# Vision tower with class token, two images per core: the first image's feed-forward as one block inside the second attention, and the rest of the back part in other slots

## The chip, the cores and the metric

One Trainium2 chip, all eight cores, each with two of the sixteen images and a full copy of the weights; no core talks to another. The time of an execution is that of the slowest core, in microseconds on the device. A core has five engines with a queue of instructions each, which wait for one another through semaphores: TensorE (PE in the rows; PEld is its weight load), VectorE (DVE), ScalarE (ACT), GpSimd (POOL) and SyncE (SP), which issues most DMAs. TensorE writes into eight PSUM banks of 128 x 512 floats, here `bank0` to `bank7`.

## The reference

Per image: a token embedding from x of 512 x 256 x 4, a class token put in front (513 rows of 256), one causal latent attention block with 16 heads, and a feed-forward block with ternary weights.

```python
h = einsum('bhid,oi,od->bho', x, weighted_sum, weight)            # 512 tokens x 256
h = concatenate([broadcast(cls_tok), h], axis=1)
h = h + attention(layernorm(h))      # c_kv = x W_kv_down; k, v from c_kv; rotary part of 32; W_o
h = h + ffn(layernorm(h))

def ternary_linear(x, w):
    alpha = mean(abs(w))
    w_t = sign(w) * (abs(w) > 0.5 * alpha)
    rms = sqrt(sum(x * x)) / sqrt(d)
    return (x / (rms + 1e-8)) @ w_t.T
def ffn(x):                          # 256 -> 1024 -> 256
    return ternary_linear(gelu(ternary_linear(x, w_up)), w_down)
```

## The kernel before, in words

The 512 tokens of an image are four tiles of 128 rows, taken as two pairs (`p` = 0, 1). Products run in the fp32r format; operands that need more precision are split into a high half, copied by ScalarE, and a low half, the remainder, made by VectorE (`low`, line 1103). The class token's row is the same for all images and is carried along as one row of 256 (`row`).

The program is written out engine by engine; what each engine does, in which order, follows from one table, `parts` (line 299). It has four parts: the front of image 0 (embedding, projections); attention of image 0 beside the front of image 1; attention of image 1 beside the back of image 0; and the back of image 1 with both feed-forwards. A part with an attention runs in steps, one per head and five more at the end (`LAG` = 4), and each step has three slots, so that slot n lies in step n // 3. In a step TensorE makes the scores of one head in three pieces (`scores`, lines 1539 and 1543), VectorE takes their row maxima (line 1299), and four steps later TensorE makes the transposed scores (lines 1572 and 1576), ScalarE the exponentials (line 919) and GpSimd the mask (line 772). Every fourth step the values of four heads are summed (line 1590), every second one the shifts of two heads become rows (line 1553).

At the end of each slot every engine runs the fillers that the table names there by a letter, one chunk each:

- `b` and `B`: back part of image 0, pair 0 and 1, six chunks each; `d` and `D` the same for image 1. Chunks: normalise the attended rows of two tiles (line 1717 on TensorE transposes them, lines 1324 to 1331 on VectorE; GpSimd's line 858 makes the part of the class token first); fT1, their transposes and halves (lines 1524, 895, 1103); y, the product with W_o, added to `h`, with its moments (1504, 1341 to 1347); the norm (GpSimd's power, line 758, then 1353 to 1356 and 1113); fT2, transposes and halves again.
- `g` and `e`: feed-forward of image 0 and 1, eleven chunks. Eight units of up product (four matmul pairs into one bank, line 1504), Gelu and square on ScalarE (1005, 1010), split on VectorE (1375, 1103), sum of the squares on GpSimd (882, 886), and two units later the down product (line 1765). Once per pair TensorE sums the squares over the partitions (`sum_squares`), and VectorE's `final` (1394 to 1398) scales and adds.
- `t`: the class token's row through its norm and feed-forward, five chunks; `u`: making the ternary weights.

What runs where in PSUM is planned ahead: scores take banks 0, 1 and 6 in turn, transposed scores 2 and 3, the sum over values 7, and fillers beside an attention 4 and 5; in the last part fillers take any of 0 to 5. A unit waits until the reader before has emptied its bank.

The feed-forward's rings (`g_sb`, `g_sq`) lie in `probs_room`, the room of the exponentials, so it can only run when the attention is over. `g_acc` is one tile, `prod`. The tables that this change touches:

```python
        B_SLOTS = [[15, 18, 21, 27, 38, 41], [15, 23, 25, 33, 45, 50]]
        SCHEDULE_3 = "tgDgtdgDgdggdDtgdgDdgDgdteDeegeeeteeeee"
```

The first is the slots of `b` and `B` in the second attention, the second the order of chunks in the last part.

## Time and profile before

| | before |
|---|---|
| median of 3 runs | 269.18 us (268.51 to 270.96) |
| the profiled execution's own time | 270.62 us |
| its span, slowest core (core 0) | 268.7 us (all cores 261.9 to 268.7) |
| TensorE busy | 243.2 us, 91% |
| VectorE busy | 180.4 us, 67% |
| ScalarE busy | 115.5 us, 43% |
| GpSimd busy | 79.7 us, 30% |
| mean granted TensorE clock, core 0 | 0.948 |

The span is the time from a core's first to its last instruction; 1.9 us of the execution lie around it. Busy time of TensorE counts a matmul from its issue to its modelled end, so that neighbours overlap; a stretch with TensorE busy throughout is one in which its queue did not run dry. In rows of the timeline "x8" is the number of instructions merged into the row, and what stands in brackets is idle time just before the row and the engine that ended it. TensorE's granted clock is 1.00 at 2.4 GHz and 0.50 at 1.2 GHz.

### The profile page before, as it was taken

Reading aid. Unit: us, or ns where it says so; the run is one execution under the profiler, and the core shown is the slowest. Engines: PE = TensorE matmul, PEld = TensorE weight load, DVE = VectorE, ACT = ScalarE, POOL = GpSimd, SP = SyncE. Lnnn points to the kernel's source line nnn. Section 1 sums busy time; section 2 is a strip of 40 time slices with the busy share of each in tenths; the row PEclk is TensorE's granted clock in tenths of the full one; section 3 lists DMA queues with packets and bytes.
Section 4 is the critical chain, followed back from the end, with each engine's and each line's share of the span. In section 5 each row is a group of like instructions: output and inputs, shape, how many; then the busy total and the mean of one; then the engine's idle time right before and its main releaser. Section 6 shows DMA issues by size and latency. Waiting matters only on the chain.

```text
span 268.7 us, 4939 instructions; the slowest of 8 cores (261.9 to 268.7 us)
## 1 busy us (share of the span) xinstructions
PE 243.2 (91%) x1822; PEld 193.9 (72%) x1822; DVE 180.4 (67%) x451; ACT 115.5 (43%) x217; POOL 79.7 (30%) x128
## 2 busy tenths in 40 slices
PE   8589599989899999999998999999988869979793
PEld 8489466789677667677675768857564769979693
DVE  0495836458976859456688977758322798988882
ACT  1074421332353455356453545446572633306430
POOL 0424110002112157122186312232222543264441
PEclk9979959999999999999999999999986988999986
DMA  6898025999932538873244220220000000000031
GB/s 88 182 314 227 14 64 193 190 215 192 249 140 59 153 142 263 167 208 85 65 101 97 59 62 2 61 59 0 2 0 0 2 0 4 0 0 2 0 119 39
DMA packets 14253, 25.65 MB, mean 95 GB/s; under 512 B 2067, under 2 KB 5526, under 8 KB 14230
## 3 DMA queue, kind: packets, MB, share of 16 engines
q1 hardware_dynamic: 13462, 23.78, 34.4%
q10 hardware_dynamic: 768, 1.56, 3.5%
q8 instruction: 14, 0.23, 0.4%
q14 instruction: 9, 0.07, 0.1%
HBM read 14.85 MB, written 7.34 MB: 83 GB/s over the span
## 4 chain that ended last, share of the span: by engine, by line
PE 63%; DVE 14%; issue 6%; ACT 5%; DMA 5%; POOL 4%; ACTq 1%; POOLq 0%; SPq 0%; DVEq 0%
PE bank L1504 16%; PE bank L1572 9%; PE bank L1590 8%; PE bank L1539 7%; PE bank L1576 7%; PE bank L1553 5%; DMA x_in<-in_x 5%; PE bank L1810 4%; PE bank L1543 3%; PE bank L1765 2%; DVE row_max L1299 2%; DVE qk L1375 2%; PE bank L1524 2%; DVE qk L1103 2%; ACTq L898 1%
## 5 line engine op out<-in xcount | busy, mean ns | idle before, releaser
L1299 DVE TENSOR_REDUCE row_max<-bank 128x1 f32<-128x384 f32 (+3 forms) x128 | 57.7, 484 | 15.4 <-PE bank L1543 14.4
L919 ACT ACTIVATE probs_room<-bank 128x512 f32<-128x512 f32 (+1 forms) x96 | 48.4, 525 | 43.0 <-PE bank L1576 42.6
L1572 PE MATMUL bank<-q_stack,k_stack 80*128 80x512 f32 (+3 forms) x128 | 47.9, 387 | 1.0 <-ACT probs_room L919 1.0
L772 POOL TENSOR_SCALAR_AFFINE_SELECT probs_room<-probs_room 128x256 f32<-128x256 f32 x64 | 25.1, 415 | 79.0 <-ACT probs_room L919 79.0
L1539 PE MATMUL bank<-k_stack,q_stack 80*128 80x384 f32 (+3 forms) x128 | 38.2, 341 | 1.7 <-DVE row_max L1299 1.0
L1572 PEld LDWEIGHTS bank<-q_stack,k_stack 80*128 80x128 f32 x128 | 25.4, 199 | 3.4 <-issue 1.6
L1539 PEld LDWEIGHTS bank<-k_stack,q_stack 80*128 80x128 f32 x128 | 22.1, 190 | 7.8 <-issue 4.8
L1765 PE MATMUL bank<-down_T,qk 128*128 128x256 f32 x128 | 19.4, 297 | 5.1 <-DVE qk L1103 5.1
L1543 PE MATMUL bank<-causal_b,ident_b 128*128 128x128 bf16 (+1 forms) x96 | 23.9, 249 | 0.0
L1590 PE MATMUL bank<-probs_room,v 128*32 128x512 f32 (+3 forms) x256 | 20.6, 466 | 2.2 <-POOL probs_room L772 2.2
L1765 PEld LDWEIGHTS bank<-down_T,qk 128*128 128x128 f32 x128 | 17.3, 202 | 5.9 <-DVE qk L1103 5.9
L1576 PE MATMUL bank<-tok_hi 66*128 66x512 f32 (+1 forms) x64 | 20.8, 331 | 0.0
L1576 PE MATMUL bank<-q_cross,k_cross 66*128 66x512 f32 (+1 forms) x64 | 20.7, 323 | 0.0
L1590 PEld LDWEIGHTS bank<-probs_room,v 128*32 128x32 f32 x256 | 8.2, 116 | 14.6 <-issue 13.4
L1005 ACT ACTIVATE probs_room<-bank 128x512 f32<-128x512 f32 x16 | 9.5, 593 | 19.3 <-PE bank L1504 12.3
L1553 PE MATMUL bank<-const,shift 128*2 128x128 f32 x128 | 16.6, 272 | 0.0
L1543 PEld LDWEIGHTS bank<-causal_b,ident_b 128*128 128x128 bf16 x96 | 9.3, 97 | 9.8 <-issue 5.1
L1553 PEld LDWEIGHTS bank<-const,shift 128*2 128x2 f32 x128 | 9.5, 84 | 6.8 <-issue 2.9
L1810 PE MATMUL bank<-tok_hi,xT_hi 128*128 128x256 f32 x48 | 8.7, 305 | 6.2 <-ACT xT_hi L895 6.2
L825 POOL TENSOR_SCALAR probs_room<-x_in,const 128x512 uint8<-128x512 f32 x8 | 12.5, 1561 | 4.3 <-DVE const L1226 3.7
L1103 DVE TENSOR_TENSOR qk<-probs_room,qk 128x512 fp32r<-128x512 f32 x16 | 13.1, 817 | 0.5
L1375 DVE CAST qk<-probs_room 128x512 fp32r<-128x512 f32 x16 | 9.8, 614 | 5.3 <-ACT probs_room L1005 5.0
(199 smaller groups left out, 489.0 us busy)
## 6 DMA issues: line engine op xcount, KB each, us to landing
qk_scratch<-qk SPq DMA_DIRECT2D x8, 512.0 KB, 4.8
x_in<-in_x SPq DMA_DIRECT2D x12, 256.0 KB, 7.7
q_stack<-qk_scratch SPq DMA_DIRECT2D x16, 192.0 KB, 3.5
k_stack<-qk_scratch SPq DMA_DIRECT2D x16, 192.0 KB, 4.0
qk_scratch<-qk SPq DMA_DIRECT2D x8, 256.0 KB, 5.0
probs_room<-in_x SPq DMA_DIRECT2D x4, 256.0 KB, 9.6
x_in<-in_L_ffn_w_up SPq DMA_DIRECT2D x1, 1024.0 KB, 11.0
x_in<-in_L_ffn_w_down SPq DMA_DIRECT2D x1, 1024.0 KB, 6.6
```

The source lines that it names most:

```text
L772: ins = nc.gpsimd.affine_select(pair, pair, [[0, 2], [1, P]], ALU.is_ge, 0.0, base=0, channel_multiplier=-1)
L919: nc.scalar.activation(probs_T[:, at % P_RING, 512 * u:512 * u + n], of("sT", *head, u)[:, 0:n], ACT.Exp, scale=SCALE).then_inc(drained[ba ...
L1299: last = nc.vector.reduce_max(row_max[:, hd % 2, i:i + 1], of("s", k, hd, u)[:, c:c + P * (i + 1)], AX_X)
L1504: last = nc.tensor.matmul(dst, lhsT, rhs, start=n == 0, stop=n == len(pairs) - 1)
L1539: nc.tensor.matmul(dst[:, c:c + n], q_stack[0:ROWS, slot, i * P:i * P + P], k_stack[0:ROWS, slot, 0:n], start=i == tiles[0], stop=False, s ...
L1543: last = nc.tensor.matmul(dst[:, c:c + P * len(tiles)], ident_b[:, :], causal_b[:, :].unsqueeze(1).broadcast_to([P, len(tiles), P]), start ...
L1553: last = nc.tensor.matmul(dst[2 * DR:CROSS, i * P:i * P + P], shift[:, i, 2 * m:2 * m + 2].bitcast(F32), ident, start=True, stop=True)
L1572: nc.tensor.matmul(dst[:, c:c + n], k_stack[0:ROWS, slot, keys], q_stack[0:ROWS, slot, j * P:T], start=j == tiles[0], stop=False, skip_gro ...
L1576: last = nc.tensor.matmul(dst[:, c:c + n], k_cross[image][0:CROSS, hd % 2, keys], q_cross[image][0:CROSS, hd // 2 % 2, j * P:T], start=Fal ...
L1590: last = nc.tensor.matmul(bank[7][OW * n:OW * n + OW, j * P:T], v[:, image, j, hd * VW:hd * VW + OW], probs_T[:, slot, 512 * u + c:512 * u ...
L1765: last = nc.tensor.matmul(dst[:, i * D:i * D + D], data[:, m % G_RING, at_col:at_col + P], down_T[:, 2 * n + j, :], start=n + j + i + c == ...
L1810: last = nc.tensor.matmul(dst[:, i * D:i * D + D], xT(data, k, u)[:, at_col:at_col + P], w[:, 2 * n + j, :], start=n + j + i + c == 0, sto ...
```

## The change

The feed-forward of image 0 (`g`) leaves the last part and is put into the second attention, all chunks but the last in slot 33 (step 11), with the fourth chunk of the class row between the second and the third; the last chunk stands in slot 35. The class row (`t`, now seven chunks) goes to slots 14, 17, 20, 33, 36, 39 and 42. The back part of image 0 moves to slots 15 to 31. The last part keeps `d`, `D` and `e`. The feed-forward of image 0 gets rooms outside `probs_room` (spare columns of `x_in`, and `xn_next`), a sum of squares per pair, and for its up products and sums of squares the score banks 0, 1 and 6. VectorE's moments of the class row and its wait for GpSimd's power are in separate chunks. In `ffn` the sums of squares and the power stand one chunk later. The diff, without places that only rename:

```diff
-        g_sq = probs_room[:, g_first:g_first + RING * T].rearrange("p (s n) -> p s n", n=T)
-        g_sb = probs_room[:, g_first + RING * T:g_first + 2 * RING * T].rearrange("p (s n) -> p s n", n=T)
+        stage = probs_room[:, stage_first:stage_first + 2 * RING * T].rearrange("p (s n) -> p s n", n=T)
...
+        spare = x_flat[:, TT * D:TT * D + RING * T].rearrange("p (s n) -> p s n", n=T)
...
+        g_sb = [spare, stage[:, RING:2 * RING]]
+        g_sq = [halves_of(xn_next), stage[:, 0:RING]]
+        g_acc = [(prod, halves_of(xn)[:, 1]), (prod, spare[:, 0])]
...
-        F_CHUNKS, B_CHUNKS, G_CHUNKS = PAIRS * XU + 13 + S0_PIECES, 2 + 4, PAIRS * GU + 3
-        W_CHUNKS, C_CHUNKS, U_CHUNKS, T_CHUNKS = 4, 7, WEIGHTS * (ABS_STEPS + TERNARY_STEPS + 2), 5
+        F_CHUNKS, B_CHUNKS, G_CHUNKS = PAIRS * XU + 13 + S0_PIECES, 2 + 4, PAIRS * GU + 4
+        W_CHUNKS, C_CHUNKS, U_CHUNKS, T_CHUNKS = 4, 7, WEIGHTS * (ABS_STEPS + TERNARY_STEPS + 2), 7
+        SS_AT = (GU + 2, PAIRS * GU + 1)
...
-        B_SLOTS = [[15, 18, 21, 27, 38, 41], [15, 23, 25, 33, 45, 50]]
-        SCHEDULE_3 = "tgDgtdgDgdggdDtgdgDdgDgdteDeegeeeteeeee"
+        B_SLOTS = [[15, 17, 20, 23, 27, 30], [16, 18, 21, 24, 28, 31]]
+        T_SLOTS = [14, 17, 20, 36, 39, 42]
+        G_SLOT, G_LAST = 33, 35
+        SCHEDULE_3 = "ddDdDdDdDdDeeDeeeeeeeeee"
...
-            {"attend": 1, "back": 0, "schedule": slots_of(u=U_SLOTS[1], b=B_SLOTS[0], B=B_SLOTS[1])},
+            {"attend": 1, "back": 0, "schedule": slots_of(
+                u=U_SLOTS[1], b=B_SLOTS[0], B=B_SLOTS[1], t=T_SLOTS,
+                g=[G_SLOT] * 2 + [G_LAST])},
...
+        parts[2]["schedule"][G_SLOT] += "t" + "g" * (G_CHUNKS - 3)
...
+        def place_ffn_scores():
+
+            for m in range(G_CHUNKS):
+                if m < PAIRS * GU:
+                    place_in_turn(("g", 0, *divmod(m, GU)), SCORES)
+                if m in SS_AT:
+                    place_in_turn(("ss", 0, SS_AT.index(m)), SCORES)
...
+                if 3 * (step - H) == G_SLOT:
+                    place_ffn_scores()
```

TensorE in step 11 of the second attention, from the second piece of scores and transposed scores of step 10 to what follows the first piece of step 11. Before (`w_hi` and `w_lo` are W_o here, so that the last rows are y of pair 1; `tok_hi` is the room of the cross rows):

```order
L1572 MATMUL bank<-q_stack,k_stack 128x256
L1576 MATMUL bank<-tok_hi 128x256
L1539 MATMUL bank<-k_stack,q_stack 128x384
L1539 MATMUL bank<-k_stack,q_stack 128x128
L1543 MATMUL bank<-causal_b,ident_b 128x256
L1572 MATMUL bank<-q_stack,k_stack 128x512
L1576 MATMUL bank<-tok_hi 128x512
L1504 MATMUL bank<-w_hi,fT_hi 128x256 x2
L1504 MATMUL bank<-w_lo,fT_hi 128x256 x2
```

The same place in the changed kernel, its lines numbered anew (`tok_lo` is the room of the first image's halves fT2, `qk` that of the split activations; `up_T` and `down_T` are the ternary weights):

```order
L1607 MATMUL bank<-q_stack,k_stack 128x512
L1611 MATMUL bank<-tok_hi 128x512
L1539 MATMUL bank<-tok_lo,up_T 128x256 x16
L1539 MATMUL bank<-cls_x,up_T 128x2 x16
L1539 MATMUL bank<-tok_lo,up_T 128x256 x8
L1802 MATMUL bank<-down_T,qk 128x256 x8
...
L1539 MATMUL bank<-tok_lo,up_T 128x256 x8
L1802 MATMUL bank<-down_T,qk 128x256 x16
L1539 MATMUL bank<-const,xn 128x1 x4
L1802 MATMUL bank<-down_T,qk 128x256 x8
L1588 MATMUL bank<-const,shift 2x128 x4
```

Behind the first piece of step 11 stand now all 64 up and 64 down matmuls of the first image, with the class row's up product in between, ahead of the shift rows that stood behind y.

VectorE in steps 5 and 6 of the second attention. Before, between two heads' maxima stands at most one tile's normalisation:

```order
L1299 TENSOR_REDUCE row_max<-bank 128x1 x2
L1307 SCALAR_TENSOR_TENSOR shift<-row_max,neg_s 128x4
L1299 TENSOR_REDUCE row_max<-bank 128x1 x2
L1324 TENSOR_TENSOR denom<-bank,p 128x16
L1325 RECIPROCAL recip<-denom 128x16
L1328 TENSOR_TENSOR x_in<-bank,x_in 128x256
L1331 TENSOR_TENSOR xn<-x_in,recip 128x256
L1299 TENSOR_REDUCE row_max<-bank 128x1 x2
```

In the changed kernel, from the second half of step 5 to the first maximum of step 6:

```order
L1334 TENSOR_REDUCE row_max<-bank 128x1
L1342 SCALAR_TENSOR_TENSOR shift<-row_max,neg_s 128x4
L1359 TENSOR_TENSOR denom<-bank,p 128x16
L1360 RECIPROCAL recip<-denom 128x16
L1363 TENSOR_TENSOR x_in<-bank,x_in 128x256
L1366 TENSOR_TENSOR xn<-x_in,recip 128x256
L1175 TENSOR_TENSOR const<-const 1x1
L1176 TENSOR_SCALAR const<-const 1x1
L1177 RECIPROCAL const<-const 1x1
L1178 TENSOR_TENSOR const<-const 1x1
L1179 TENSOR_SCALAR row<-row,const 1x256
L1334 TENSOR_REDUCE row_max<-bank 128x1 x2
```

The class row's norm and a third normalisation of step 5 stand between the last maximum of one head and the first of the next.

TensorE behind the last sum over the values. Before, up products of the first image stand between the transposes of the attended rows (`oT`):

```order
L1590 MATMUL bank<-probs_room,v 32x128 x4
L1504 MATMUL bank<-tok_lo,up_T 128x256 x8
L1717 MATMUL bank<-const,oT 128x128 x4
L1504 MATMUL bank<-tok_lo,up_T 128x256 x8
L1504 MATMUL bank<-const,row 128x1 x2
L1717 MATMUL bank<-const,oT 128x128 x4
L1504 MATMUL bank<-tok_lo,up_T 128x256 x8
L1765 MATMUL bank<-down_T,qk 128x256 x8
```

In the changed kernel:

```order
L1625 MATMUL bank<-probs_room,v 32x128 x4
L1754 MATMUL bank<-const,oT 128x128 x12
L1559 MATMUL bank<-const,xn_next 128x128 x4
L1754 MATMUL bank<-const,oT 128x128 x4
L1539 MATMUL bank<-w_hi,fT_hi 128x256 x2
L1539 MATMUL bank<-w_lo,fT_hi 128x256 x2
```

Only the second image's back part is left there, and its first up product stands behind both y and the first transposes of fT2.

## Rows read from the trace of the kernel before

**Rows 1.** The page: busy time of each engine; the group of the row maxima

```profile
PE 243.2 (91%) x1822; PEld 193.9 (72%) x1822; DVE 180.4 (67%) x451; ACT 115.5 (43%) x217; POOL 79.7 (30%) x128
L1299 DVE TENSOR_REDUCE row_max<-bank 128x1 f32<-128x384 f32 (+3 forms) x128 | 57.7, 484 | 15.4 <-PE bank L1543 14.4
```

**Rows 2.** Stretches: length, busy us of PE, PEld, DVE, ACT, POOL, granted clock, DMA

```profile
145.27:169.54 24.27, 24.14 (x184) 17.88 (x183) 19.38 (x56) 12.44 (x25) 7.94 (x17) 1.00 0.20 48
169.54:189.56 20.02, 19.75 (x149) 13.82 (x148) 14.69 (x46) 10.85 (x22) 4.83 (x11) 1.00 0.10 23
189.56:206.81 17.25, 15.02 (x108) 8.64 (x109) 3.78 (x13) 7.67 (x17) 5.07 (x12) 0.80 0.00 1
...
206.81:264.20 57.39, 50.75 (x398) 48.60 (x394) 46.42 (x113) 23.40 (x39) 23.85 (x21) 0.94 0.05 15
```

**Rows 3.** Timeline (start, length), TensorE in steps 10 to 12 of the second attention

```profile
167.13 0.40 PE L1539 MATMUL bank<-k_stack,q_stack 80*128 80x384 f32 x2
...
169.54 0.40 PE L1539 MATMUL bank<-k_stack,q_stack 80*128 80x384 f32 x2
...
171.94 1.04 PE L1553 MATMUL bank<-const,shift 128*2 128x128 f32 x8
...
176.46 2.36 PE L1590 MATMUL bank<-probs_room,v 128*32 128x512 f32 x32
```

**Rows 4.** Timeline, TensorE in the last part: class row, up, down, y

```profile
225.97 1.93 PE L1504 MATMUL bank<-cls_x,up_T 128*128 128x2 f32 x16
...
231.16 1.12 PE L1504 MATMUL bank<-tok_lo,up_T 128*128 128x256 f32 x8
...
232.12 1.11 PE L1765 MATMUL bank<-down_T,qk 128*128 128x256 f32 x8
...
233.06 0.40 PE L1504 MATMUL bank<-w_hi,fT_hi 128*128 128x256 f32 x2
```

**Rows 5.** Timeline, links of the second image's back part

```profile
206.94 0.60 ACT L895 ACTIVATE oT<-bank 128x512 f32<-128x512 f32 x1 [5.21 <-PE bank L1590]
...
222.11 0.17 DVE L1324 TENSOR_TENSOR denom<-bank,p 128x16 f32<-128x16 f32 x1
...
232.57 0.68 DVE L1341 TENSOR_TENSOR h<-bank,h 128x512 f32<-128x512 f32 x1
...
234.68 1.13 POOL L758 TENSOR_TENSOR root<-base,const 128x4 f32<-128x4 f32 x1 [3.04 <-DVE base L1347]
...
237.50 0.15 DVE L1353 TENSOR_TENSOR col<-root 128x2 f32<-128x2 f32 x1
...
238.32 0.74 DVE L1113 TENSOR_SCALAR xn_next<-h,moments,col 128x256 f32<-128x256 f32 x2
...
240.68 0.69 DVE L1103 TENSOR_TENSOR fT_lo<-bank,fT_hi 128x512 fp32r<-128x512 f32 x1
```

**Rows 6.** Timeline, waits of TensorE in the last part, and VectorE's last row

```profile
219.90 2.00 PE L1765 MATMUL bank<-down_T,qk 128*128 128x256 f32 x8 [1.90 <-DVE qk L1103]
...
252.13 1.19 PE L1765 MATMUL bank<-down_T,qk 128*128 128x256 f32 x8 [1.45 <-DVE qk L1103]
...
265.02 0.88 DVE L1398 SCALAR_TENSOR_TENSOR xn_next<-bank,const,h 128x256 f32<-128x256 f32 x2
```

**Rows 7.** Timeline: a table load and the Gelu behind it; casts without and beside GpSimd

```profile
207.56 1.28 ACT L1005 ACT_TABLE_LOAD   x1
...
208.86 0.60 ACT L1005 ACTIVATE probs_room<-bank 128x512 f32<-128x512 f32 x1
...
223.49 0.43 DVE L1375 CAST qk<-probs_room 128x512 fp32r<-128x512 f32 x1
...
230.34 1.30 POOL L886 TENSOR_TENSOR prod<-prod,probs_room 128x512 f32<-128x512 f32 x1 [2.10 <-ACT probs_room L1010]
...
230.39 1.53 DVE L1375 CAST qk<-probs_room 128x512 fp32r<-128x512 f32 x1
```

**Rows 8.** The page: DMA issues, size of one, median us to landing

```profile
k_stack<-qk_scratch SPq DMA_DIRECT2D x16, 192.0 KB, 4.0
```

107 lines of the change are left out of this document (61 added, 46 removed).

## The prediction

> **What bounds the kernel now.** I read the page's busy shares first, then a table of stretches, then the rows inside them. TensorE is busy for 91% of the span and VectorE for 67% [rows 1], but shares mix stages. The table is cut at step 5 of the second attention, at step 11, at step 15's end, and at the end of the last sum over the values (206.81, T0 below) [rows 2]. In the first two stretches, 44.3 us, TensorE misses 0.4 us and runs at the full clock: this stage is TensorE's. An even step takes 2.41 us (167.13 to 169.54), an odd one 1.0 more for the shift rows, every fourth another 2.36 for the sum over the values, and the work of other parts that stands between comes on top in full [rows 3]. VectorE is not far behind, 19.4 of 24.3 us in the first stretch [rows 2]. The tail is different. In 57.4 us after T0 TensorE is idle for 6.6, VectorE is busy for 46.4, and the granted clock is 0.94 [rows 2]: TensorE waits 1.90 us for a split of VectorE and then needs 2.00 us for eight products that elsewhere take 1.11, and waits 1.45 us for another split [rows 4, 6].
>
> **What is moved, and its price on TensorE.** An up unit starts at 231.16, its neighbour down at 232.12, the next products at 233.06: 0.95 us for eight products, 0.12 each [rows 4]. The first image's feed-forward is eight up and eight down units, 16 x 0.95 = 15.2, and two sums of squares of eight passes, 1.9. The class token's row takes 1.93 for each of its two large sets [rows 4] and eight passes more at 0.12, in all 4.9. All this, 22.0 us, leaves a stretch where TensorE waits and enters one where it does not. The attention must get 22.0 us longer, less the 0.4 us it missed. The question is how much more, and whether the tail gives back as much.
>
> **Stalls that the attention gains.** (a) The back part of the first image now lies in slots 15 to 31 (steps 5 to 10); before it reached to slot 50. Into these six steps VectorE gets two norms (1.56 each, 237.50 to 239.06), two low halves of fT2 (0.69), one add with its moments (232.57 to GpSimd's start at 234.68, 2.1) [rows 5], and eight small operations of the class row with one of 0.42, about 2: 8.6 us in all, so 28.0 instead of 19.4. TensorE gets y of one pair (twelve products at 0.12, 1.4), two sets of transposes (0.5 each) and the row's columns (0.5), 2.9, and has 27.0. The load is uneven: steps 5 to 7 hold all four row normalisations (1.38 each, from 222.11 to the cast at 223.49) [rows 5, 7], both low halves of fT1, one add, the row's 2 us and three heads' maxima (57.7 us over 32 heads, 1.8 each [rows 1]), 16.4 us, against 14.2 of TensorE (two odd steps and an even one, 9.3, and 4.9 of the back part). TensorE is let ahead by three score banks, about a step. Nothing (the lead suffices) bounds the stall below; the excess of 2.2, and again as much because GpSimd's power for the row now stands ahead of the mask and of the products that VectorE's first normalisation needs, bounds it at 4.5. I take 2.0, near the excess. (b) In the block ScalarE must first finish an exponential and load the Gelu table, 1.28 [rows 7]; that lies under two up units and the row's set, 3.8 us. The first down needs bank 4, which the row's set has filled and VectorE empties only behind the second split: 0.7. In the middle TensorE has 1.9 us per unit, VectorE 0.43 + 0.69 and ScalarE 0.6 + 0.63, so TensorE sets the pace, with 2.8 us between an up and its down. At the end the last square, GpSimd's addition of 1.30 [rows 7] and the sum of squares stand in line behind two downs of 1.9: 0.9. Together 1.6, between 0.5 and 2.5. GpSimd's additions hold VectorE: a cast next to one took 1.53 instead of 0.43 [rows 7]. The six in the block are covered by the 2.8 us; without that cover they cost up to 6 x 1.1. (c) Behind the block the exponential table must come back, 1.28, after the copy of the shift rows; the pairs of banks let TensorE run one piece ahead, so 0.5 remains (0 to 1.3). SyncE's order is the same; its last stack load now waits for a piece behind the block, lands in 4.0 [rows 8] and has steps 12 and 13, over 8 us, before it is used: nothing. Sum: 22.0 - 0.4 + 2.0 + 1.6 + 0.5 = 25.7 us more between step 5 and T0.
>
> By the Trainium skill (ScalarE: Activation LUTs, What ACT_TABLE_LOAD costs) every switch to another set is 1.28 us of load and 1.38 us of drain, and functions of one set should be grouped, which speaks against two more switches. The trace shows 1.28 from 207.56 on and the Gelu starting right behind it, at 208.86 [rows 7]. With 2.66 the opening and the restart would cost some 1.9 us more and the sum below would be 275.7.
>
> **The tail, worked anew.** From T0 it holds only the second image's back part and block. Copy of the last sum 0.13 behind T0, 0.60 [rows 5], transposes: 1.55. Three normalisations on VectorE end at 2.9, 4.3 and 5.7 (the products of GpSimd that they need are done by then, since nothing else is queued there). From 4.3: fT1 of pair 0, ScalarE's copy, low half of 0.69: 6.4. y's last eight products behind it, at 1.2 GHz, which I expect here since TensorE has little to do since T0: 8.3. Add and moments 2.1: 10.4. GpSimd's power 1.13: 11.6. Norm 1.56: 13.2. Pair 1 interleaves: fourth normalisation to 7.7, its low half to 11.1, its y to 12.9, its add on VectorE 13.2 to 15.2. So the low half of pair 0's fT2 ends at 15.9, and the up products are let through only there. TensorE had 6.3 us of work in these 15.9: 9.6 us are lost where before the first image's units lay between. Then 15.2 + 0.95 + 1.9 (sums of squares, the last of 16 passes) + 0.5 of transposes, 0.2 of it already done: 18.3, plus about 1.6 for the lower clock of the first two units and 0.5 at the end: T0 + 36.3. Before it was T0 + 57.4. From the last product to the span's end lie 4.5 us (264.2 to 268.7), as before: T0 + 40.8 against T0 + 61.9. The tail gives back 21.1. Bounds: 34.8 instead of 36.3 with the clock full, 39.8 with two more falls like that at 219.90.
>
> **Sum.** +25.7 - 21.1 = +4.6 us. The profiled execution took 270.62 us (span 268.7); with 4.6 it is 275.2. The median of the runs is 269.18, 1.44 lower, so 273.8.
>
> **Rivals.**
> *The stalls in the attention do not come.* Three banks of lead hold and the block runs at TensorE's pace: +22.0 - 21.1 = +0.9, 270.1. For it: steps 5 to 7 had VectorE near full before, and TensorE lost only 0.4 us. Against it: VectorE had 4.9 us to spare there and has none after.
> *The tail follows VectorE's sum, not the chain (faster).* VectorE was busy for 46.4 of 57.4 us after T0 [rows 2]. What is left for it is 16 us of back part, eight splits of 1.15, two finals of 1.5, and 3 us beside GpSimd, 31 in all. If it never waits, the last result stands at T0 + 1.55 + 31, and with the 2.8 us that the store takes behind the last VectorE row (265.90 to 268.7) [rows 6] the tail is 35.4, which gives back 26.5. With no stall in the attention that is -4.5: 264.7. It decides from where the tail gives back 3 us more than the attention takes, so both must hold. Against it: the two pairs share each link of the chain, and with one pair's copy, power or product running VectorE has only the other pair's part.
> *The clock stays low.* TensorE's work in the back part is thin, and each wait in the block that follows may bring another fall to 1.2 GHz as at 219.90, where eight products took 0.9 longer and the next eight as much [rows 6]. Two more falls cost 3.5: 277.3, with VectorE late in the attention up to 279. For it: the granted clock was 0.80 in the thin stretch before T0 [rows 2]. Against it: at 252.13, behind a wait of 1.45, eight products took 1.19, so a wait alone does not do it.
> By the Trainium skill (TensorE: Matmul & The Clock Gate, What's actually happening) the lower clock is the default and activity releases it; by that rule the low clock would hold for the whole thin part, which the trace bears out as far as the 0.80 goes.
>
> **How the numbers follow.** The forecast (both stalls in part, chain-bound tail) has 0.45, the low clock 0.17, no stalls 0.28, the VectorE-bound tail 0.10. The predicted time is the first's, 273.8. About 1% is what a measurement here can tell from no change: below 266.5 lies only the VectorE-bound tail (0.10), within 1% no stalls (0.28), above 271.9 the other two (0.62). The range reaches from 268.5, between no stalls at 270.1 less the 1.5 us of a full clock, to 278.5; it leaves out the VectorE-bound tail and the upper end of the low clock, together 0.17. The likeliest case's own range is 272 to 276.5.
>
> **What the profile after would show.** Step 5 to the last sum over the values: 61.5 us before, 87.2 by this. From there to the end: 40.8. In steps 6 and 7 TensorE waiting for row maxima. The block, first up to last down, at about 20.3 us, with a wait of 0.7 at the first down and 0.9 ahead of the second sum of squares. Three table loads from the block on instead of one. In the tail the first up product 14 to 16 us behind the last sum over the values, the clock down ahead of it. I am wrong if the attention grows by less than 23 us or the tail shrinks by more than 24.

## The result, and the profile after

The changed kernel takes 286.17 us (median of five; 283.81 to 287.75, and one at 315.92) against 269.18: a ratio of 1.0601, 95% interval 1.0518 to 1.0684. The medians lie 17.0 us apart, by the ratio it is 16.2 us, where 4.6 were predicted; the time is outside the range. The profiled execution took 283.81 us. Single executions of most kernels, here those of 286.17 and 315.92 us, ran in a slower state, in which the cores of a die show a lower granted clock than the others; a median is over all executions and a ratio over the rest alone, so that a ratio is not the quotient of two medians.

The first fence is the page's line of busy times, which answers to [rows 1]. TensorE has 6.4 us more of busy time in a span that is 11.7 us longer (280.4 on the page's core against 268.7).

```profile
PE 249.6 (89%) x1822; PEld 194.6 (69%) x1822; DVE 176.4 (63%) x451; ACT 118.5 (42%) x219; POOL 79.7 (28%) x128
```

The stretches of core 0 after the change answer to [rows 2]: step 5 to step 11, step 11 to step 16 (with the block), step 16 to the end of the last sum over the values (T0), and T0 to the last product. Columns as there: length, busy us of PE, PEld, DVE, ACT, POOL, granted clock, DMA.

```profile
141.05:176.90 35.85, 32.24 (x208) 23.81 (x207) 26.06 (x86) 13.82 (x27) 9.71 (x19) 0.86 0.15 34
176.90:224.38 47.48, 45.08 (x316) 35.68 (x314) 27.81 (x70) 22.62 (x40) 15.43 (x19) 0.89 0.07 21
224.38:243.09 18.71, 16.52 (x104) 8.39 (x104) 0.37 (x2) 7.26 (x16) 6.17 (x14) 0.73 0.00 1
243.09:276.67 33.58, 26.83 (x208) 24.20 (x208) 26.29 (x70) 13.68 (x22) 11.32 (x9) 1.00 0.02 6
```

Before, the first two stretches took 24.27 and 20.02 us at a granted clock of 1.00 [rows 2]. Now they take 35.85 and 47.48 at 0.86 and 0.89: TensorE ran part of them at 1.2 GHz. The last stretch shrank from 57.4 at 0.94 to 33.58 at 1.00.

The clock differs a little from core to core, so the comparisons below use the median over the eight cores of the profiled execution, each cut at its own steps. "At 1.2 GHz" is the time in the stretch with a granted clock of 0.50 (twice what the mean clock of the stretch lacks to 1.00, times its length), "idle" that without a running product, both in us.

| kernel | steps 6, 7: length / at 1.2 GHz / idle | steps 11, 12 (block) | step 5 to T0 | T0 to the last product |
|---|---|---|---|---|
| before | 7.2 / 0 / 0 | 9.8 / 0 / 0 | 61.7 / 6.8 / 2.6 | 57.3 / 6.8 / 6.6 |
| after | 15.9 / 7.8 / 3.1 | 38.5 / 13.7 / 2.1 | 101.0 / 30.2 / 8.1 | 33.6 / 0 / 6.7 |

The attention grew by 39.3 us and the tail gave back 23.7; the forecast had 25.7 and 21.1.

TensorE's timeline on core 0, steps 6 and 7 (start, length, engine, line, operation; in brackets the idle time before the row and what ended it), shows where the first stretch at 1.2 GHz begins:

```profile
147.48 0.66 PE L1754 MATMUL bank<-const,oT 128*128 128x128 f32 x4 [0.35 <-DVE x_in L1363]
...
152.66 0.57 PE L1539 MATMUL bank<-const,row 1*128 1x1 f32 x4 [2.23 <-DVE x_in L1363]
...
154.83 1.11 PE L1559 MATMUL bank<-const,xn 128*128 128x128 f32 x4 [0.49 <-DVE fT_lo L1130]
...
155.88 1.86 PE L1588 MATMUL bank<-const,shift 128*2 128x128 f32 x8
```

TensorE waits 2.23 us in front of the class row's columns; behind that wait the shift rows take 1.86 us instead of 1.04 [rows 3]. VectorE works through that wait: the class row's normalisation (L1179), two row maxima and then the fourth normalisation of the back part (152.09), for which the columns wait. The first of the four (144.65) had itself waited 1.20 us for GpSimd's product:

```profile
144.65 0.42 DVE L1363 TENSOR_TENSOR x_in<-bank,x_in 128x256 f32<-128x256 f32 x1 [1.20 <-POOL x_in L886]
...
150.58 0.44 DVE L1179 TENSOR_SCALAR row<-row,const 1x256 f32<-1x256 f32 x1
150.95 0.73 DVE L1334 TENSOR_REDUCE row_max<-bank 128x1 f32<-128x384 f32 x2
151.62 0.15 DVE L1359 TENSOR_TENSOR denom<-bank,p 128x16 f32<-128x16 f32 x1
...
152.09 0.42 DVE L1363 TENSOR_TENSOR x_in<-bank,x_in 128x256 f32<-128x256 f32 x1
```

The block and what follows it, TensorE on core 0:

```profile
177.91 2.15 PE L1539 MATMUL bank<-tok_lo,up_T 128*128 128x256 f32 x16
179.90 1.84 PE L1539 MATMUL bank<-cls_x,up_T 128*128 128x2 f32 x16
...
183.09 1.18 PE L1802 MATMUL bank<-down_T,qk 128*128 128x256 f32 x8 [0.29 <-DVE const L1283]
...
196.70 1.05 PE L1539 MATMUL bank<-const,xn 128*128 128x1 f32 x8 [1.11 <-POOL xn L911]
197.62 1.40 PE L1802 MATMUL bank<-down_T,qk 128*128 128x256 f32 x8
198.95 1.87 PE L1588 MATMUL bank<-const,shift 128*2 128x128 f32 x8
...
203.56 0.47 PE L1607 MATMUL bank<-q_stack,k_stack 80*128 80x512 f32 x1 [0.27 <-ACT probs_room L947]
...
204.82 3.23 PE L1539 MATMUL bank<-cls_g,down_T 128*128 128x2 f32 x16
...
209.92 3.39 PE L1625 MATMUL bank<-probs_room,v 128*32 128x512 f32 x32
```

Inside the block the products take what was priced: 16 products in 2.0 us, the row's set in 1.84. The waits in it are 0.29 and 1.11. Behind the wait of 1.11 the last downs, the shift rows, the row's second set (3.23 against 1.93 [rows 4]) and the sum over the values (3.39 against 2.36 [rows 3]) run slowly, in two runs at 1.2 GHz with scores at full speed between them.

In the tail the links stand as in the forecast, but at the full clock. The first up product that needs the low half is let through at 257.69, 14.6 us behind T0:

```profile
243.81 1.53 PE L1754 MATMUL bank<-const,oT 128*128 128x128 f32 x12 [0.72 <-ACT oT L923]
...
253.09 0.50 PE L1539 MATMUL bank<-w_hi,fT_lo 128*128 128x256 f32 x2 [0.76 <-DVE fT_lo L1130]
...
257.69 0.51 PE L1539 MATMUL bank<-fT_lo,up_T 128*128 128x256 f32 x2 [0.89 <-DVE fT_lo L1130]
```

Seven of the eight cores have this tail at 1.00. Core 3 is the exception: the same tail has 11.2 us at 1.2 GHz there, and it takes 35.0 us instead of 33.6.

```profile
238.33:273.34 35.01, 30.50 (x209) 27.47 (x208) 26.47 (x70) 13.78 (x22) 11.15 (x9) 0.84 0.02 7
```

### The profile page after: what moved, and what is told of

It is laid out like the page before. It is cut to its first block, busy times and chain, and to the rows that moved or that the text cites. A ratio compares the mean times of both kernels' runs of the same rounds, so it can differ in the third digit from the quotient of the medians.

```text
span 280.4 us, 4940 instructions; the slowest of 8 cores (277.4 to 281.4 us)
## 1 busy us (share of the span) xinstructions
PE 249.6 (89%) x1822; PEld 194.6 (69%) x1822; DVE 176.4 (63%) x451; ACT 118.5 (42%) x219; POOL 79.7 (28%) x128
## 4 chain that ended last, share of the span: by engine, by line
PE 54%; DVE 14%; issue 10%; POOL 7%; ACT 7%; DMA 4%; ACTq 1%; POOLq 0%; SPq 0%; DVEq 0%
PE bank L1539 13%; PE bank L1607 7%; PE bank L1625 7%; PE bank L1574 6%; PE bank L1611 6%; PE bank L1588 4%; DMA x_in<-in_x 4%; PE bank L1847 4%; PE bank L1802 2%; PE bank L1578 2%; DVE row_max L1334 2%; ACT probs_room L947 2%; POOL probs_room L801 2%; POOL probs_room L854 2%; ACTq L926 1%
## 5 line engine op out<-in xcount | busy, mean ns | idle before, releaser
L1334 DVE TENSOR_REDUCE row_max<-bank 128x1 f32<-128x384 f32 (+3 forms) x128 | 58.6, 485 | 26.3 <-PE bank L1578 24.9
L1625 PE MATMUL bank<-probs_room,v 128*32 128x512 f32 (+3 forms) x256 | 22.7, 502 | 3.2 <-POOL probs_room L801 3.2
L1625 PEld LDWEIGHTS bank<-probs_room,v 128*32 128x32 f32 x256 | 8.8, 122 | 17.1 <-issue 16.1
L1802 PE MATMUL bank<-down_T,qk 128*128 128x256 f32 x128 | 18.4, 291 | 0.8 <-DVE qk L1130 0.5
L1588 PE MATMUL bank<-const,shift 128*2 128x128 f32 x128 | 18.2, 290 | 0.0
L1802 PEld LDWEIGHTS bank<-down_T,qk 128*128 128x128 f32 x128 | 16.6, 196 | 1.2 <-DVE qk L1130 1.2
L1611 PEld LDWEIGHTS bank<-tok_hi 66*128 66x128 f32 x64 | 12.9, 202 | 0.1
L923 ACT ACTIVATE fT_hi<-bank 128x512 fp32r<-128x512 f32 x10 | 6.0, 595 | 16.0 <-PE bank L1559 16.0
L1359 DVE TENSOR_TENSOR denom<-bank,p 128x16 f32<-128x16 f32 x8 | 1.3, 163 | 17.9 <-PE bank L1754 17.9
```

The costliest lines, as they stand in the source:

```text
L1334: last = nc.vector.reduce_max(row_max[:, hd % 2, i:i + 1], of("s", k, hd, u)[:, c:c + P * (i + 1)], AX_X)
L1588: last = nc.tensor.matmul(dst[2 * DR:CROSS, i * P:i * P + P], shift[:, i, 2 * m:2 * m + 2].bitcast(F32), ident, start=True, stop=True)
L1611: last = nc.tensor.matmul(dst[:, c:c + n], k_cross[image][0:CROSS, hd % 2, keys], q_cross[image][0:CROSS, hd // 2 % 2, j * P:T], start=Fal ...
L1625: last = nc.tensor.matmul(bank[7][OW * n:OW * n + OW, j * P:T], v[:, image, j, hd * VW:hd * VW + OW], probs_T[:, slot, 512 * u + c:512 * u ...
L1802: last = nc.tensor.matmul(dst[:, i * D:i * D + D], data[:, m % G_RING, at_col:at_col + P], down_T[:, 2 * n + j, :], start=n + j + i + c == ...
```

## The experiments

**The theories.** A (the one put forward): TensorE waits for a late VectorE or GpSimd inside the attention, and behind such a wait the granted clock is at 1.2 GHz for a while (13.7 us of steps 11 and 12 in the table); this running at half speed, which the sum did not hold, is most of the 12 us missed. B: VectorE is overfull with the packed back part, and the clock only marks that. C: the block's place costs it. E: the block by itself lets the clock fall. D: a block in the drain is slow through ScalarE. F: low clock or not, TensorE is held by others for as long. Each ratio below is to the kernel before, executed alongside.

**The packing alone** (in the kernel before).

```diff
-        B_SLOTS = [[15, 18, 21, 27, 38, 41], [15, 23, 25, 33, 45, 50]]
+        B_SLOTS = [[15, 17, 20, 23, 27, 30], [16, 18, 21, 24, 28, 31]]
```

> The kernel before with one line changed: the first image's back part in the slots that the changed kernel gives it (last chunk in slot 31 instead of slot 50); the feed-forward and the class row stay in the last part. The prediction's term (a) said that this packing alone costs 2.0 us (0 to 4.5): 271 us. Theory A (a wait of TensorE of about 2 us, then a stretch at the low granted clock): the class row's columns, for which TensorE waited 2.20 us in the changed kernel, are not there, so no such wait and no fall of the clock in step 7; steps 5 to 10 take 25 to 28 us, the time is 269 to 273. Rival B (VectorE's share of the packed work alone holds TensorE): steps 5 to 10 take 31 to 33 us, as in the changed kernel without the 2.9 us of class-row products, and the time is 276 to 279, whether the clock falls or not.

273.58 us, ratio 1.0147 (1.0088 to 1.0207): 0.6 us above A's range, 2.4 below B's. Steps 5 to 10 take 28.6 us, against A's 25 to 28 and B's 31 to 33; steps 6 and 7 take 9.8 with 0.5 idle and the clock at 1.00, and step 5 to T0 takes 63.9: the attention pays 2.2 us for the packing, where term (a) said 2.0. Another 2.2 us are in the tail (59.5 at 11.7 us of 1.2 GHz, against 57.3 at 6.8). B falls, since the same packed back part is here without the 15.9 us; what is missing in these steps is the class row.

**The class row's columns earlier, the block later, and both with the back part spread out** (in the changed kernel).

```diff
-        T_SLOTS = [14, 17, 20, 36, 39, 42]
+        T_SLOTS = [5, 8, 11, 36, 39, 42]
```

> The changed kernel with the class row's first three chunks in slots 5, 8 and 11 instead of 14, 17 and 20, ahead of the back part instead of among it; nothing else moves. Theory A: the 2.20 us wait of the class row's columns for bank 4 behind the fourth normalisation goes, and with it the stretch at 1.2 GHz (about 153 to 164) that follows it; steps 5 to 10 shrink from 35.8 to 27 to 30 us, the time from 286 to 278 to 281. Rival B (VectorE is overfull with the packed back part wherever the class row stands): the wait moves to another consumer of VectorE, steps 5 to 10 take 33 us or more, the time stays within 284 to 287.

```diff
-        T_SLOTS = [14, 17, 20, 36, 39, 42]
-        G_SLOT, G_LAST = 33, 35
+        T_SLOTS = [14, 17, 20, 45, 48, 51]
+        G_SLOT, G_LAST = 42, 44
```

> The changed kernel with the feed-forward block three steps later (slot 42 instead of 33, the class row's last chunks three steps later as well); the packing is the same. Theory A: the wait and the fall of the clock in step 7 stay as they are; the second fall, behind the block, comes three steps later, and fewer full steps follow it; the time falls by 0 to 4 us, to 282 to 286. Rival C (the block's place is what costs, because it cuts the run of score steps): with four steps between the back part's end and the block, the waits inside the block (0.29 and 1.11) go and the time falls by over 5 us, to under 281.

```diff
-        B_SLOTS = [[15, 17, 20, 23, 27, 30], [16, 18, 21, 24, 28, 31]]
-        T_SLOTS = [14, 17, 20, 36, 39, 42]
-        G_SLOT, G_LAST = 33, 35
+        B_SLOTS = [[15, 18, 21, 27, 35, 38], [15, 20, 25, 33, 41, 44]]
+        T_SLOTS = [5, 8, 11, 51, 54, 57]
+        G_SLOT, G_LAST = 48, 50
```

> The changed kernel with three numbers altered: the back part spread out to slot 44, nearly as before the change, the class row's first chunks in slots 5, 8, 11, and the block in slot 48, the first step with no scores of its own. Theory A: with the packing's waits gone the clock stays up in steps 5 to 10, which take 24 to 27 us as before the change; the block still stops the value sums behind it, but there are only four steps left to slow; the time is 268 to 275. Rival B (VectorE's sum decides, wherever the chunks stand): VectorE has the same instructions as in the changed kernel, and the time stays above 280. Rival D (the block is too late: softmax of the last heads waits behind Gelu on ScalarE): steps 5 to 10 are short, but the drain grows by 10 us or more, 278 to 284.

With the class row early: 281.32 us, 1.0431 (1.0384 to 1.0478), 0.3 above A's range. Steps 5 to 10 take the 28.6 us of the packed-only kernel, and steps 6 and 7 its 9.8. But a stretch at 1.2 GHz came with the columns, of 3.4 to 6.8 us ahead of step 5 on all eight cores: on core 6 the columns stand at 138.83, and the windows there (figures as in the stretches above) show it although the one wait of TensorE just before is of 0.25 us.

```profile
130.00:135.00 5.00, 5.00 (x36) 3.94 (x33) 4.24 (x16) 2.96 (x7) 1.24 (x4) 1.00 0.28 61
135.00:140.00 5.00, 4.75 (x31) 3.30 (x30) 4.76 (x13) 2.47 (x6) 5.00 (x6) 1.00 0.29 70
140.00:145.00 5.00, 5.00 (x24) 2.00 (x27) 4.82 (x10) 1.19 (x2) 3.04 (x4) 0.52 0.58 134
```

So a long wait is not needed for the clock to fall. What else let it fall here stays open; the columns (0.60 us of products of one column) and shift rows stand just ahead of it. They are not needed for it either: in the changed kernel core 3 has 3.4 us at 1.2 GHz in step 4, next to a wait of 0.78 us and far from the columns, while the other seven cores have none there.

With the block later: 286.94 us (285.51 to 289.91; no ratio on record), at or above the end of A's range at 286, attention 100.4 with 32.4 at 1.2 GHz. The stretch behind the block moved with it, and nothing is gained: C, under 281, falls. With everything loose and the block in the drain: 278.44 us, 1.0278 (1.0209 to 1.0348). Steps 5 to 10 are back at 24.3 us, the attention is at 90.2, and the 16.9 us at 1.2 GHz lie between the block and T0. That is 3.4 above A's range, while B's rule, over 280, did not hold either. The time lies in D's 278 to 284, but D's cause is not there: on core 0 TensorE waits for ScalarE's exponentials in that drain for 0.30, 0.54 and 0.17 us, as it did before the change (0.29, 0.54, 0.17).

**The class row out of the attention** (seven chunks in the last part), with the block as in the change, and with the loose back part and the block in slot 48.

```diff
-        SCHEDULE_3 = "ddDdDdDdDdDeeDeeeeeeeeee"
+        SCHEDULE_3 = "tdtdDtdDdDtdDtdDteeDteeeeeeeeee"
...
-                u=U_SLOTS[1], b=B_SLOTS[0], B=B_SLOTS[1], t=T_SLOTS,
+                u=U_SLOTS[1], b=B_SLOTS[0], B=B_SLOTS[1],
...
-        parts[2]["schedule"][G_SLOT] += "t" + "g" * (G_CHUNKS - 3)
+        parts[2]["schedule"][G_SLOT] += "g" * (G_CHUNKS - 3)
```

> The changed kernel with the class row taken out of the second attention and put into the last part, its seven chunks among the back part of image 1; packing and block as they are. Theory A (TensorE's wait for bank 4 and its products of one and two columns let the granted clock fall to 1.2 GHz, in step 7 and again behind the block, and the run at that clock is the unpriced cost): steps 5 to 10 go back to those of the packed-only kernel, the block loses 1.5 us and step 12 3.6, and the stretches at the low clock around 150 to 164 and 205 to 215 go; the attention loses 13 to 16 us, the tail takes 3 to 5 back, the time is 271 to 276. Rival E (the block by itself lets the clock fall, with its sums of squares and the switch of tables): only the first stretch goes, the attention loses 8 to 10 us, the time is 279 to 283.

> The class row in the last part, the back part spread out to slot 44, the block in slot 48. Theory A: no wait over 1 us and no products of one or two columns stand in steps 5 to 15, so that these take what they took before the change; the block's 18 us of products stand in the drain, and the tail gives back about as much as in the changed kernel less the class row: 264 to 270, and with the packed-only kernel's 2 to 4 us gone as well it could be under the kernel before. Rival D (the drain with the block in it is slow for its own reason, ScalarE's tables and the sums of squares, as in the spread-out kernel with the block in slot 48): 271 to 275.

The first took 278.79 us, 1.0336 (1.0230 to 1.0443). Steps 6 and 7 are at 9.8 again with 0.5 idle: 2.6 of the 3.1 us of waiting there are the class row's. Steps 11 and 12 take 32.7 with 6.8 at 1.2 GHz instead of 13.7: half of that run stays without the row, so E, the block by itself, holds for that half. The attention lost 12.7 us, nearer to A's 13 to 16 than to E's 8 to 10 (4.9 of it are the row's own products by the prediction's count), but the tail took back 5.7, with 12.0 us at 1.2 GHz in it, so the time is 2.8 above A's range and 0.2 below E's. The second took 275.85 us, 1.0114 (1.0014 to 1.0213), the best placing of the moved feed-forward, but over A's 264 to 270, 0.9 above D's 271 to 275, and still not faster than the kernel before.

**TensorE kept busy in its waits.** Products of 128x512 whose result nobody reads, into bank 7, which is free there, are put into one, two and three places of the changed kernel: ten in front of the row's columns, six in front of the second sum of squares, six in front of the row's second set.

```diff
+                def spin(n, *unit):
+                    pe.wait_ge(drained[7], before[unit])
+                    for _ in range(n):
+                        nc.tensor.matmul(bank[7][:, :], w_hi[:, 0:P], w_hi[:, 0:512], start=True, stop=True)
...
+                    spin(10, "o", 2, 0)
                     row_to_columns(4, 2)
...
+                        if image == 0 and p == 1:
+                            spin(6, "o", 2, 1)
...
+                    spin(6, "o", 2, 1)
                     pe.wait_ge(s_cls, 5)
                     dst = claim("cls", 6)
```

> The changed kernel with ten products of 128x512 added in front of the class row's columns, about 2 us of TensorE at full clock, whose result is never read (bank 7, free there): they lie in the 2.20 us in which TensorE would wait for bank 4. No wait is taken away and nothing else moves. Theory A: TensorE is busy through that wait, the clock doesn't fall in step 7 (no stretch at 0.50 between 150 and 164), and with more work the kernel is faster: 280 to 283 us against 286. Rival F (the low clock there is only a mark, and VectorE's work holds TensorE by as much): no gain, 285 to 288.

> The changed kernel with the added products in two of the three places: in the wait in front of the class row's columns and in the wait of 1.11 us in front of the second sum of squares, not in front of the class row's down products behind the block. If the wait in the block lets the clock fall there: the stretches at 0.50 behind the block shrink as with all three (1.7 us of low clock from the block to step 13), and without the third group's 1.2 us of added work the time is 280 to 282. If it is the class row's down products of two columns behind it, together with the exponentials' 0.75 us: a stretch at 0.50 from about 203 to 213 stays, 282 to 285.

> As the kernel with ten added products, and six more of 128x512 in front of the block's second sum of squares (in its wait of 1.11 us) and six in front of the class row's down products behind the block (on the path, 1.2 us). Theory A: the stretch at 0.50 behind the block (198 to 202 and 205 to 215) goes or shrinks as well; the time is 276 to 281. Rival F: the added products cost what they take, 1 to 3 us more than without, 286 to 290. Between the two (281 to 285): the fall behind the block has another cause than the wait and the thin products.

The kernel does more and is faster. One place: 283.92 us, 1.0475 (1.0409 to 1.0542); that is 0.9 above A's range and 1.1 below F's, and its interval still meets the changed kernel's (from 1.0518). Two places: 281.62 us, 1.0386 (1.0307 to 1.0465), in A's range and clear of the changed kernel's interval. Three: 281.38 us, 1.0350 (1.0244 to 1.0456), 0.4 above A's range. TensorE in steps 6 and 7 with one place, core 0:

```profile
152.34 2.56 PE L1720 MATMUL bank<-w_hi 128*128 128x512 f32 x10
154.83 0.60 PE L1539 MATMUL bank<-const,row 1*128 1x1 f32 x4
...
156.97 0.66 PE L1559 MATMUL bank<-const,xn 128*128 128x128 f32 x4 [0.51 <-DVE fT_lo L1130]
```

and with two places, behind the block, where nothing was added behind the sum of squares:

```profile
192.32 1.55 PE L1720 MATMUL bank<-w_hi 128*128 128x512 f32 x6
193.71 0.97 PE L1539 MATMUL bank<-const,xn 128*128 128x1 f32 x8
194.54 1.19 PE L1808 MATMUL bank<-down_T,qk 128*128 128x256 f32 x8
195.66 1.03 PE L1588 MATMUL bank<-const,shift 128*2 128x128 f32 x8
...
199.43 0.47 PE L1607 MATMUL bank<-q_stack,k_stack 80*128 80x512 f32 x1 [0.75 <-ACT probs_room L947]
...
200.22 1.95 PE L1539 MATMUL bank<-cls_g,down_T 128*128 128x2 f32 x16
...
203.76 3.33 PE L1625 MATMUL bank<-probs_room,v 128*32 128x512 f32 x32
```

The same downs, shift rows and row set as above take 1.19, 1.03 and 1.95 us instead of 1.40, 1.87 and 3.23; the sum over the values is still slow. The stretches of steps 6 and 7 and of steps 11 and 12 with two places, core 0, have the clock at 1.00 and 0.95; after the change they took 16.96 us at 0.74 and 36.94 at 0.86.

```profile
146.71:159.94 13.23, 12.35 (x79) 9.18 (x78) 11.11 (x35) 4.96 (x10) 2.13 (x5) 1.00 0.14 35
173.79:207.60 33.81, 32.76 (x256) 27.60 (x255) 20.68 (x51) 16.31 (x27) 13.15 (x13) 0.95 0.06 13
```

Over the cores, steps 6 and 7 go from 15.9 to 13.2 and steps 11 and 12 from 38.5 to 33.8: the fillers took away 2.7 and 4.7 us, 7.4 in all, although they are themselves 0.3 and 0.4 us longer than the waits that they fill. Not all of the 4.7 is the second place's: with the first place alone steps 11 and 12 already took 37.2 (33.8 to 39.1 on the cores), so the second brought 3.4. In step 5 to T0 6.0 us were gained (101.0 to 95.0), and the tail, with 7.4 us at 1.2 GHz this time, took 1.5 of them back (35.1). F falls for these places. That the third place helps can't be told: steps 11 and 12 take 34.4 with it.

**Is it the wait or the thin products, and for whom does TensorE wait?** The row's columns go into bank 7 instead of bank 4; and, apart from that, its one-column products are replaced by wide ones on other data (that kernel leaves out the class row's columns).

```diff
-                place_filler(("cls", n))
+                if n == 4:
+                    turn[FILLERS] += 1
+                else:
+                    place_filler(("cls", n))
...
+                if k == attended[-1]:
+                    place(("cls", 4), 7)
```

> The changed kernel with the class row's first columns put into bank 7, which is free between the last value sum of the first attention and the first of the second, instead of bank 4; the banks of all other units stay. The wait of 2.20 us for bank 4 goes, the products of one column and their place stay. If the wait is what lets the clock fall in step 7 (A1): no stretch at 0.50 there, steps 6 and 7 lose 5 to 6 us, the time is 279 to 282. If the thin products alone are (A2): the wait goes, the stretch at 0.50 stays in most cores, 2 to 3 us are gained, 283 to 284.

```diff
-                        last = product(dst[:, t:t + 1], [(row[0:1, 1, t * P:t * P + P], one)])
+                        if n == 4:
+                            last = product(dst[:, 0:512], [(w_hi[:, 0:P], w_hi[:, 0:512])])
+                        else:
+                            last = product(dst[:, t:t + 1], [(row[0:1, 1, t * P:t * P + P], one)])
```

> The changed kernel with the four products of one column that make the class row's columns (slot 20) replaced by products of 512 columns of other data; the class row's values are therefore wrong from there on, and all that waits and follows is the same. The wait of 2.2 us in front of them stays. If the wait is enough for the fall (A1): the stretch at 0.50 around 150 to 164 stays on all cores, steps 6 and 7 are as long as in the changed kernel, the time is 285 to 288. If the thin products are needed (A2): no such stretch, 282 to 284.

Another bank brought 284.98 us, 1.0523 (1.0448 to 1.0599), and steps 6 and 7 still have 3.0 us idle and 9.4 at 1.2 GHz. The wait only moved, on core 0 to two later places:

```profile
151.65 0.60 PE L1544 MATMUL bank<-const,row 1*128 1x1 f32 x4 [0.63 <-DVE row L1184]
...
155.40 0.90 PE L1564 MATMUL bank<-const,xn 128*128 128x128 f32 x3 [1.99 <-DVE fT_lo L1135]
```

So neither A1 nor A2 is met, because the edit did not do what it was meant to: bank 4 was not the cause, VectorE is late as a whole, and its next consumer waits instead. With wide products the kernel took 286.58 us, 1.0562 (1.0498 to 1.0627), with 7.9 us at 1.2 GHz and 2.9 idle in steps 6 and 7, as in the changed kernel. For this place A1 holds: behind the wait on VectorE the clock falls without the products of one column. They do not make it fall by themselves here either, since with the ten fillers they follow at 154.83 and the clock stays at 1.00. The shift rows, which are thin too, stand behind the wait in all of these kernels.

**All of it, and the kernel before.** Two more places: in the drain, ahead of each of the last four heads' transposed scores and of the last sum over the values. They are added to the changed kernel with three places, to that with bank 7 and the two later places, and to the kernel before.

```diff
+                def spin_drain(n):
+                    unit = ("s", attended[-1], H - 1, 1)
+                    pe.wait_ge(*read(*unit))
+                    for _ in range(n):
+                        nc.tensor.matmul(of(*unit)[:, :], w_hi[:, 0:P], w_hi[:, 0:512], start=True, stop=True)
...
                         if head:
+                            if not head_at(step):
+                                spin_drain(2)
                             transposed_scores(*head, 0)
...
+                            if not head:
+                                spin_drain(6)
                             sum_values(part, parts[part]["attend"], hd // GH)
```

> The changed kernel with the added products in all three places and in the waits of the drain. Theory A: no stretch at 0.50 from step 5 to the end of the value sums; that stretch takes 97 to 100 us against 107.6 in the changed kernel and 67.4 before, and the time is 278 to 281. The difference to the prediction's attention is then the class row's 2.6 us of waiting for VectorE and about 1 to 3 us of work that the prediction sized too low. Rival F: 283 or more.

> The same with the added products of 128x512 in the block (six in front of the second sum of squares, six in front of the class row's down products) and with such products in the waits of the drain as well (two in front of each of the last four heads' transposed scores, six in front of the last value sum, into a bank that is free by then). Theory A: no stretch at 0.50 is left between 140 us and the end of the value sums on most cores; 275 to 279. What is then still above the kernel before is the moved work without any fall of the clock: packing 2.3, thin products, waits in the block. Rival F: 281 or more.

> The kernel before with added products of 128x512 in the waits of the drain alone (two in front of each of the last four heads' transposed scores, six in front of the last value sum). In the kernel before the granted clock falls there too (195 to 202 in most cores), behind waits of 0.29, 0.54 and 1.47 us. Theory A: with TensorE busy in these waits the clock stays up, the last value sum takes 2.4 us instead of 4.1; the time is 265 to 268, below the kernel before. Rival F: the added products cost 0 to 2.8 us, 269 to 272.

With all places: 279.95 us, 1.0267 (1.0219 to 1.0314), in A's range and under F's 283; step 5 to T0 takes 92.5 us with 1.7 at 1.2 GHz (the expectation's 107.6 and 67.4 were cut one step earlier; cut there it is 98.2). With bank 7 and no filler in step 7: 281.93 us, 1.0446 (1.0369 to 1.0523), attention 95.4, and of the 10.2 us at 1.2 GHz that are left 6.8 to 10.2 lie in steps 6 to 8; the time is over A's 275 to 279 and in F's range (281 or more), but A's condition, no stretch at 1.2 GHz, was not met. The kernel before with a full drain took 271.20 us, 1.0018 (0.9968 to 1.0068), in F's 269 to 272 and not in A's 265 to 268. Its drain lost the 6.8 us at 1.2 GHz, and step 5 to T0 went from 61.7 to 60.6, but the tail then had 10.2 us at 1.2 GHz instead of 6.8 and took 57.8. So A holds for the clock of the drain but not for the time: 1.1 us were gained there, and the tail took 0.5 of them back; the rest is less than the interval can tell. No version tried is faster than the kernel before.

## Why the prediction was wrong

The direction was right, and the mechanism in outline: a stage full of TensorE work took in the moved work in full, and the tail gave back about as much. The step that failed is "stalls that the attention gains", 4.1 us by (a), (b) and (c), where the attention grew by 39.3 instead of 25.7. Its 13.6 us (the medians of the table) are:

- **The clock inside the attention, 7.4 us, priced at nothing.** The sum took every wait at its own length. The runs with fillers show that behind the waits in steps 6 and 7 TensorE lost another 2.7 us, and in steps 11 and 12 another 4.7, of which about 3.4 behind the wait in front of the second sum of squares. The low clock was a rival, but in the tail, where TensorE seemed to have little to do; the tail ran at 1.00 on seven cores. The row that should have said it was there: before the change steps 5 to 15 ran at 1.00 with 0.4 us idle, and the drain at 0.80 [rows 2], with no wait over 0.54 us ahead of the fall (shown below).
- **VectorE's lateness from the class row, 2.8 us.** Term (a) put 2.0 for packing and row together. The packing alone cost 2.2 in the attention; the row came on top: steps 6 and 7 take 13.2 with the clock up against 9.8 without the row, of which 0.6 are the columns. Both causes that (a) named can be seen on core 0. GpSimd's power for the row (0.72 us) stands ahead of the mask and the products, and VectorE's first normalisation waits 1.20 us for them (144.65), where with the packing alone it does not wait for GpSimd at all; and some 1.1 us of the row's norm stand ahead of the fourth normalisation. How much each adds to the 2.8 was not tested. What TensorE then waited for was that normalisation, not the row maxima that the prediction expected, and VectorE's sum over steps 5 to 10 was lower than forecast (26.1 us busy for 28.0). The bound of 4.5 nearly holds both (5.0).
- **The block, 2.3 us.** With the clock up, steps 11 and 12 take 33.8 us, 25.4 more than with the packing alone, against 23.1 for the terms that lie there (15.2, 1.9, twice 1.93, 1.6, 0.5). Of this 3.4 us still ran at 1.2 GHz, which explains up to 1.7, and 0.4 is what the six fillers are longer than their wait; what the rest is was not shown. The waits themselves were sized well: 0.29 for 0.7, 1.11 for 0.9, and 0.27 to 0.75 at the return of the exponentials for 0.5.
- About 1 us lies in the other steps, half of it behind step 12 (27.4 to T0 against 26.9 with the packing alone); it was not traced.

The kernel with all places filled bears this out: with 1.7 us at 1.2 GHz left its attention takes 92.5, still 5.1 above the forecast's 87.4, and 2.8 and 2.3 are 5.1. The waits of the drain before the change that stand ahead of its fall (199.5 on core 0):

```profile
189.59 0.47 PE L1572 MATMUL bank<-q_stack,k_stack 80*128 80x512 f32 x1 [0.29 <-ACT probs_room L919]
...
197.01 0.47 PE L1572 MATMUL bank<-q_stack,k_stack 80*128 80x512 f32 x1 [0.54 <-ACT probs_room L919]
...
198.46 0.38 PE L1572 MATMUL bank<-q_stack,k_stack 80*128 80x256 f32 x1 [0.17 <-ACT probs_room L919]
```

**The tail** was 2.6 us better: 23.7 given back instead of 21.1. The chain stood as worked out (low half done at T0 + 14.6 for 15.9, with 6.2 us of TensorE lost for 9.6), without the 1.6 us for a low clock. That this clock stayed up was luck rather than reasoning: on core 3 it fell, and the tail took 1.4 us more. The sum of both errors, 13.6 less 2.6, is 11.0; by the ratio the kernel is 16.2 us slower, 11.6 more than forecast. The rest was not traced; the time to step 5 alone differs from core to core, 137.2 to 145.3 us over both kernels.

Neither sign of being wrong that the prediction named came up (an attention that grows by under 23 us, a tail that shrinks by over 24): it had no sign for an attention that grows by too much.

**The rivals.** No stalls: excluded. A tail at VectorE's sum: it gave back 23.7, not 26.5, and the chain still held it (6.7 us idle, as 6.6 before, and VectorE busy for 26.3 of 33.6 us). The low clock: right in kind, wrong in place and too small. Against it the prediction had set that one wait of 1.45 at 252.13 was followed by products at full speed. That reading stopped too early: the clock fell about 2 us behind the wait, as the windows of the kernel before around it show (core 0), and the next down unit, at 256.79, took 1.46.

```profile
250.00:255.00 5.00, 3.55 (x27) 2.79 (x26) 4.16 (x10) 1.72 (x3) 1.56 (x2) 0.91 0.00 0
255.00:260.00 5.00, 5.00 (x32) 4.90 (x32) 4.65 (x7) 1.98 (x4) 3.07 (x3) 0.75 0.46 158
```

In the changed kernel the falls come 1.3 and 1.7 us behind the wait on core 0: at 154.0 behind the one that ended at 152.66, and at 198.4 behind the one that ended at 196.70.

**The table loads.** The loads in the block and behind it stood at 178.62 and 201.52, 1.28 us each, and on core 0 the exponential began 0.02 us behind the second. The drain that the Trainium skill adds (ScalarE: Activation LUTs, What ACT_TABLE_LOAD costs) did not show:

```profile
178.62 1.28 ACT L1032 ACT_TABLE_LOAD   x1
...
201.52 1.28 ACT L947 ACT_TABLE_LOAD   x1
202.82 0.87 ACT L947 ACTIVATE probs_room<-bank 128x512 f32<-128x512 f32 x2
```

## What to carry to other kernels

Work moved out of a stage that TensorE limits into another that it limits gains only the idle time that it removes; here the tail's idle time stayed at 6.6 to 6.7 us, so there was nothing to win, and each new wait came on top. In a stage with TensorE full at the full clock, price a new wait of 1 to 2 us with what follows it as well: here it cost another 2.7 to 4.7 us at 1.2 GHz. Look for the fall up to 2 us behind the wait, not only right behind it. Before rearranging such a stage, fill the suspected wait with products that nobody reads: if the kernel gets faster, as it did here with two places, the low clock was part of the cost; where TensorE waits for others anyway, as in the drain of the kernel before, it gained no time.

## What the runs showed of the hardware

Added work made the kernel faster: 16 products of 128x512 in two waits took the ratio to the kernel before from 1.0601 to 1.0386. The clock does not follow idle time alone: the tail, 33.6 us with 6.7 idle in many waits of 0.25 to 0.9, was granted 1.00 throughout on seven of eight cores, while steps 6 and 7, with 3.1 us idle of which 2.23 in one piece, fell to 1.2 GHz on all eight, and with the class row early the clock fell behind a wait of 0.25 us. Nor is it the same each time: on core 3, and with two places filled on five of the cores, the same tail had stretches at 1.2 GHz.

What the low clock costs depends on what else TensorE waits for. In steps 6 and 7 7.8 us of it cost 2.7 us; in the tail of core 3 11.2 us of it cost 1.4, and TensorE's idle time fell there from 6.7 to 4.5; in the drain of the kernel before, filling the waits took 6.8 us of it away and gained 1.1.

By the Trainium skill (TensorE: Matmul & The Clock Gate, What's actually happening) the low clock is the default and activity releases it; the fillers agree with that in steps 6 and 7, where the time at 1.2 GHz went from 7.8 us to none. The thin tail at 1.00 on seven cores is not what the prediction made of it.
